# The step tables of one MLP sequence, laid out anew around its transposing transfers

## What was changed

The tables of `second` get new contents, and the transposing transfers of a sequence become four entries, one for each tile, instead of one. The wait for the joined tiles is made at tile 0 alone. The tables of the mixing of x (MIX_AT, MIX_STEPS) stay as they are.

```diff
-SECOND_SP = "S0 O0 S1 X3 S2 T2 S3 T3 S4 S5 S6 S7 R0 R1 R2 R3 R4 R5 R6 R7"
-SECOND_POOL = "S1 P2 S2 S3 S4 P3 S5 S6 S7 B1"
-SECOND_ACT = ("S0", "", "S1", "N2 S2", "H201", "H223 S3", "N3", "S4 H301 D201", "H323 D223", "S5", "D301 S6", "D323 S7", "m0 m1",
-              "m2 m3", "m4 m5", "m6 m7")
-SECOND_DVE = ("S0", "X2", "M2 S1 F2", "", "S2 X3 M3", "", "F3 J201 S3", "J223", "S4", "C3 J301 S5",
-              "J323", "S6", "S7", "", "", "")
+SECOND_SP = "S0 O0 S1 X3 S2 T20 T21 T22 T23 S3 T30 T31 T32 T33 S4 S5 R0 S6 R1 R2 R3 R4 R5 R6 S7 R7"
+SECOND_POOL = "S1 P2 S2 S3 S4 P3 S5 B1 S6 S7"
+SECOND_ACT = ("S0", "", "S1", "N2 S2 H20", "H21 H22 S3", "H23", "N3 H30", "H31 H32 S4 D20", "H33 D21 D22 D23", "S5", "S6 D30", "D31 D32 D33", "m0 m1", "S7 m2", "m3 m4 m5", "m6 m7")
+SECOND_DVE = ("S0", "X2 M2", "F2 S1", "S2", "X3", "M3 F3", "S3 J20 J21 J22 J23", "", "S4", "J30 J31 S5 C3", "J32", "J33", "", "S6", "", "S7")
@@ turn_halves
-                if s > 1:
+                if s > 1 and tiles[0] == 0:
                     sp.wait_ge(joined, (s - 1) * 8)
@@ second, on the sync queue
                     elif step[0] == "T":
-                        turn_halves(int(step[1]))
+                        turn_halves(int(step[1]), (int(step[2]),))
```

## The program it belongs to

```python
cond = silu(c) @ wc.T + bc
sh1, sc1, g1, sh2, sc2, g2 = split(cond, 6)
h = _ln(x) * (1 + sc1) + sh1
x = x + g1 * _gqa_attn(h, wq, wk, wv, wo)
h = _ln(x) * (1 + sc2) + sh2
x = x + g2 * (gelu(h @ w1.T + b1) @ w2.T + b2)
```

## The kernel as it stood

| what | value |
| --- | --- |
| median of 3 runs | 1416.48 us (1416.14 to 1418.04) |
| profiled execution's own time | 1418.17 us |
| its span | 1416.2 us |
| TensorE busy | 1381.6 us (98%) |
| VectorE busy | 881.1 us (62%) |
| ScalarE busy | 763.5 us (54%) |
| GpSimd busy | 641.7 us (45%) |
| mean granted TensorE clock | 0.997 of full |

### Its profile

How to read it: one execution, slowest core, us unless ns; L and a number is a source line. 1 busy time by engine, 2 the same in 40 slices (tenths; PEclk the granted TensorE clock), 3 DMA queues, 4 the chain that set the end, 5 groups by cost and what they waited for, 6 DMA issues and landing times.

```text
span 1416.2 us, 19196 instructions
## 1 busy us (share of the span) xinstructions
PE 1381.6 (98%) x6681; PEld 991.2 (70%) x6681; DVE 881.1 (62%) x1481; ACT 763.5 (54%) x1375; POOL 641.7 (45%) x279
## 2 busy tenths in 40 slices
PE   6999999999999999999999999899999999999998
PEld 4655565665656566565567878788888888888886
DVE  3687787686777768677665565755475355733243
ACT  6377758576675856667756556534443344422221
POOL 3067687685867768587810085412032010311012
PEclk9999999999999999999999999999999999999999
DMA  8332222423233242323259685476662865546523
GB/s 285 88 90 59 67 92 82 123 78 106 57 91 96 83 117 80 110 57 87 78 165 266 137 277 152 156 253 193 179 193 66 303 189 164 155 156 195 149 82 119
DMA packets 163438, 193.85 MB, mean 137 GB/s; under 512 B 59960, under 2 KB 84552, under 8 KB 163344
## 3 DMA queue, kind: packets, MB, share of 16 engines
q1 hardware_dynamic: 163344, 192.64, 45.3%
HBM read 108.91 MB, written 40.93 MB: 106 GB/s over the span
## 4 chain that ended last, share of the span: by engine, by line
PE 82%; DVE 6%; SPq 3%; DMA 3%; ACT 2%; POOL 2%; issue 1%; DVEq 0%; ACTq 0%; POOLq 0%
PE acc L2388 18%; PE proj_bank L1183 13%; PE turn L2375 9%; PE key_bank L1267 8%; PE pv_bank L1276 7%; PE row_bank L1254 7%; PE up L2375 7%; PE up L1645 4%; PE acc L2339 3%; DVE neg_max L994 2%; PE sum_bank L1286 2%; SPq L559 2%; DMA gate_now<-gate_scratch 1%; POOL probs_sum L689 1%; PE proj_bank L1193 1%
## 5 line engine op out<-in xcount | busy, mean ns | idle before, releaser
L994 DVE TENSOR_REDUCE neg_max<-row_bank 128x1 f32<-128x512 f32 x512 | 337.7, 684 | 139.1 <-PE row_bank L1254 135.2
L818 ACT ACTIVATE probs<-key_bank 128x512 f32<-128x512 f32 x512 | 299.7, 598 | 159.4 <-PE key_bank L1267 149.0
L689 POOL TENSOR_TENSOR probs_sum<-probs_sum,probs 128x2048 f32<-128x2048 f32 x62 | 285.6, 4607 | 14.1 <-ACT probs L818 7.3
L2388 PE MATMUL acc<-w_t,hidden 128*128 128x512 f32 x1152 | 269.4, 390 | 0.3 <-DVE hidden L2231 0.3
L2388 PEld LDWEIGHTS acc<-w_t,hidden 128*128 128x128 f32 x1152 | 215.8, 188 | 46.7 <-DVE hidden L2231 1.7
L1267 PE MATMUL key_bank<-q_stack,k_stack 128*128 128x512 f32 x512 | 217.4, 428 | 3.3 <-ACT probs L818 2.8
L1254 PE MATMUL row_bank<-k_stack,q_stack 96*128 96x512 f32 x512 | 203.3, 408 | 4.4 <-DVE neg_max L994 2.9
L689 POOL TENSOR_TENSOR probs_sum<-probs 128x2048 f32<-128x2048 f32 x31 | 142.6, 4600 | 81.7 <-ACT probs L818 81.7
L1839 POOL TENSOR_TENSOR y<-y,resid 128x512 f32<-128x512 f32 x30 | 41.4, 1416 | 264.9 <-DVE y L2152 264.9
L1267 PEld LDWEIGHTS key_bank<-q_stack,k_stack 128*128 128x128 f32 x512 | 96.1, 188 | 83.3 <-issue 46.9
L1254 PEld LDWEIGHTS row_bank<-k_stack,q_stack 96*128 96x128 f32 x512 | 96.3, 188 | 38.9 <-DVE neg_max L994 17.1
(11 more groups left out here) (219 smaller groups left out, 1890.1 us busy)
## 6 DMA issues: line engine op xcount, KB each, us to landing
ring<-w1s_scratch SPq DMA_DIRECT2D x168, 256.0 KB, 3.7
q_stack<-spare SPq DMA_DIRECT2D x384, 64.0 KB, 2.0
hid_scratch<-spare SPq DMA_DIRECT2D x36, 256.0 KB, 4.9
spare<-hid_scratch SPq DMA_DIRECT2D x36, 256.0 KB, 2.7
xa<-in_x_dram SPq DMA_DIRECT2D x8, 1024.0 KB, 10.0
resid<-in_x_dram SPq DMA_DIRECT2D x8, 1024.0 KB, 7.2
x_scratch<-resid SPq DMA_DIRECT2D x8, 1024.0 KB, 4.5
spare<-in_L_cond_w_dram SPq DMA_DIRECT2D x32, 256.0 KB, 3.3
```

What stands on the lines that cost most here:

```text
L689: nc.gpsimd.tensor_tensor(probs_sum[:, :, :], first_in[:, :, :], probs[kt][:, :, :], ALU.add).then_inc(added, 1)
L818: nc.scalar.activation(probs[kt][:, r, :], key_bank[r % 2][:, :], ACT.Exp).then_inc(exp_done, 1)
L994: nc.vector.tensor_reduce(out=neg_max[:, g % 2, i:i + 1], in_=row_bank[(g + i) % 2][:, :], op=ALU.max, axis=AX.X, negate=True).then_inc(ro ...
L2388: last = nc.tensor.matmul(acc[tt][:, :], hidden[n % 2][i][:, tt * P:tt * P + P], w_t[:, j, 2 + k, :], start=(own == 0 and m == 0), stop=(o ...
```

## Measured

New time over old: 0.9974, so close to no change.

| what | before | after |
| --- | --- | --- |
| median of 6 runs, first comparison | 1417.62 us | 1413.24 us (1411.51 to 1414.07) |
| ratio, first comparison | | 0.9974 (0.9963 to 0.9985) |
| median, second comparison (21 and 11 runs) | 1416.22 us | 1413.13 us |
| ratio, second comparison | | 0.9978 (0.9969 to 0.9987) |
| span of the first trace | 1416.2 us | 1411.5 us |

The change makes the kernel faster, by 4.4 us in the first comparison and by 3.1 us in the second. The three runs before the prediction had a median of 1416.48 us; a ratio is always taken to the kernel before in the same comparison.

A forecast was written before the change was run, and what follows sets the result against it. The prediction took TensorE to set the time in MLP sequence 1. About 6 us regained less 1 us taken back gave 5.0 us net, 1416.5 - 5.0 = 1411.5 us, range 1410.0 to 1415.0 us.

The forecast's parts named there:

- The rival: Rival for the earlier front steps alone: earlier transposes and S4 stores are the cause; 3.5 to 5 us faster, no chance given.
- TensorE bounds this sequence, and what is recovered reaches the end: MLP sequence 1: TensorE sets the time at 2.72 us per twelve matmuls; nothing after the losses waits noticeably.
- VectorE's second wait: Ahead of hidden 13: with S7 and S6 later and the bias at about 869, hidden 13 should be in time.
- About 6.0 us are lost from the wait at down 10 to the paired products: TensorE, sequence 1: ten groups, 27.2 us, take 31.4 us; with 1.76 us idle ahead of down 10, about 6.0 us lost.
- The second wait returns most of 4.2 us: Behind down 10: having hidden 13 in time returns most of the other 4.2 us.
- The first wait: Store queue ahead of down 10: sequence 3's transposes start 2 to 3 us earlier, S5 runs by about 883 to 884.
- 1 us is given back in the crowded steps: ScalarE steps 3 to 8 hold more, hidden 6 to 8 have 0.2 to 0.4 us slack each; 1 us taken back.
- The strongest way to the other side: F3's wait, crowded ScalarE steps 6 to 10 and late S6, S7 lose about 8 us anew: 1418.5 us; slower 0.08.

## Looking back

### Why the prediction was right, and where it missed

The main cause of the gain is that TensorE no longer waits for hidden tile 13 of sequence 1, the input of the down product 13. That tile was late because GpSimd added the bias to the residual (6.4 us for four tiles) just while VectorE, ahead of that tile, made sums and low parts with both inputs in SBUF. With nothing changed but the place of that bias, some 24 us earlier on GpSimd, the kernel took 1412.87 instead of 1414.9 us, ratio 0.9988 (0.9979 to 0.9998), and the wait of 1.73 us was gone. With the whole change except that move the ratio was 0.9995 (0.9985 to 1.0004), against 0.9978 (0.9969 to 0.9987) with it, though in another comparison. "The stretch" below is the time from the first down product of sequence 1 to the first product of the pair 2/3; without any wait it would take 81.6 us. With no fall of the clock it took 86.30 us before and 83.71 us after, and 2.46 of these 2.59 us were gained behind the start of the down product 10. Moving the bias alone gave 2.08 us of that. The rival, that the earlier transposes and the stores behind them carry the gain, fell: with only the earlier steps of ScalarE (0 to 9) and VectorE (0 to 8) changed, the ratio was 1.0004 (0.9994 to 1.0013) and the wait at the down product 13 stayed.

Point by point:

- *TensorE bounds this sequence, and what is recovered reaches the end.* Right. Between the first traces the stretch became 4.83 us shorter and the span 4.7 us, between the second ones 2.59 and 2.5 us.
- *VectorE's second wait, S7 and four mixing steps ahead of hidden 13 beside GpSimd's additions, goes.* Right in mechanism, and the bias was the part that counted: with S7 and the mixing steps left ahead of hidden 13 and the bias alone moved, the wait was gone. The low of s_more (the second tile of S7) and two lows of x took 5.26 us beside the additions and 1.98 us away from them. The Trainium skill, "SBUF — State Buffer", section "Who interferes with whom", says that `tensor_tensor` with both inputs in SBUF contends with GpSimd's reads; the traces agree: a low of x went from about 1.74 to 0.64 us, while the low of hidden, with one input in PSUM, took 0.69 us in the midst of the additions. One operation with both inputs in SBUF, the low of gated, also kept its 0.68 us there, so overlapping the additions does not slow every such operation.
- *About 6.0 us are lost from the wait at down 10 to the paired products.* This sum was too large as a regular loss. The same sum in a second trace of the kernel before is 1.94 + 2.60 = 4.5 us. The first trace held a fall of the clock to half behind the second wait, which made one group of matmuls 4.23 us long instead of 3.02 and slowed the next: from the start of down 13 on it took 12.66 us against 11.02, that is 1.6 us more. The prediction took those rows for waiting that a new order cures.
- *The second wait returns most of 4.2 us.* Too much for the same reason. The move of the bias gave 1.7 us by the runs and 86.30 - 84.35 = 1.95 us by the stretches; the whole change gave 2.46 us behind down 10.
- *The first wait: the transposes of sequence 3 start 2 to 3 us earlier and S5 runs by 883 to 884, just enough.* The direction was right, and the size failed. The transposes started 1.3 us earlier (869.24 against 870.57): those of sequence 2 started 1.5 us earlier and not 2, and took 11.05 us instead of 10.42. S5 ran at 883.84, inside the forecast but 1.05 us earlier where the wait to be closed was 1.76 us. In the first trace that was just enough, but only because TensorE had lost 1.0 us more than before on the way there; in the second down 10 waited 1.10 us, against 1.94 us before. There the high part of hidden 10 was done at 885.30, but VectorE began its low part only at 886.07, behind the low of s_more, slowed to 1.23 us, and the copy of the conditioning (0.69 us), which the new table puts ahead of hidden 10; the prediction had no term for either, and no run tested the copy by itself. Counted from the first down product, down 10 started 0.78 us earlier in the first pair of traces and 0.13 us earlier in the second.
- *1 us is given back in the crowded steps.* Right in size. Without the wait at down 10 itself, TensorE lost 0.16 us on the way to it before and 1.14 and 0.87 us after, in the two traces. A part of it is a wait of 0.47 and 0.15 us ahead of down 5, as the high part of S3, ahead of gelu 5 on ScalarE, waits for the stores of S2 (2.16 us in the first trace); the prediction had looked for it at hidden 6 to 8.
- *The strongest way to the other side, 8 us lost anew.* Only the 1 us of the crowded steps came. The late S6 and S7 did not hold up the first paired product; later in that pair one product waits 0.16 and 0.52 us for a ring load, and 0.20 us in the second trace of the kernel before.

The forecast was 5.0 us for 1411.5 us. Measured were 4.4 us (1413.24 against 1417.62) and, with more runs, 3.1 us (1413.13 against 1416.22). The direction held. By its own terms the forecast had 1.8 - 1.0 = 0.8 us up to down 10 and 4.2 us behind it; the first pair of traces gave 0.78 and 4.05 us, the second 0.13 and 2.46 us. The size was too large by the fall of the clock (1.6 us) and by the wait at down 10 that came back. That the first comparison still came within 0.6 us of the forecast is partly luck, as its interval leaves the gain between 2.1 and 5.2 us.

What stays open: how the rest of the gain divides between the earlier front and the new order of S6 and S7. The earlier front alone shortened the stretch by 1.3 us in one trace but moved the timed runs by nothing that their interval (at most 0.8 us gained) shows. The move of the bias together with the late S6 and S7 left a loss of 0.17 us behind down 10, as good as the whole change, and yet its timed runs gave 0.9993 (0.9984 to 1.0003), no more than the bias by itself. Open too is the clock's share in the timed gain. The runs list a mean granted clock, in steps of 0.001: in the second comparison it is 0.9985 over 31 runs of the kernel before and 0.9992 over 11 of the changed one, worth up to 0.0007 x 1416 = 1.0 us of the 3.1 as an estimate. Where the clock fell in those runs no trace shows.

### What to carry to other kernels

When VectorE is late ahead of TensorE, compare the mean time of the same operation in other stretches: the lows of 1.7 us here, which take 0.64 us elsewhere, had GpSimd's additions beside them, and moving GpSimd's work into a gap where it waits for a store costs one word in a table. Before a sum is made from TensorE's rows, read the granted clock of that stretch: rows slowed by a fall of the clock are no wait, and whether the fall comes again is seen only in a second trace. A wait can vanish from a trace because the engine that waited comes later, as at down 10 here; so count the start of such a product from a fixed point, and not the wait alone.

### What was not expected of the hardware

The same wait of TensorE, 1.73 to 1.76 us at the same place, was followed by a fall of the granted clock from 2.4 to 1.2 GHz in one trace (0.50 from 909 to 911 us) and by none in two others (the group behind it took 3.02 us in both). From that product to the end of the stretch the kernel before took 12.66 us with the fall and 11.02 us without, which gives about 1.6 us as the price of one fall. Such falls are not bound to this place: in four of the eight traces the granted clock was also below full for some microseconds between 25 and 55 us, down to 0.69 to 0.77 as a mean over 5 us. VectorE's writes to PSUM suffer as well when both inputs are in SBUF: two of them took 3.49 us beside GpSimd's additions and 1.30 us without. GpSimd loses as well: its four additions took 6.39 us beside them and 5.96 us in their new place.
